# A decoder's cross-attention: the value products of two heads issued alternately into two halves of a bank

**Profiler page.** How to read it: one execution, slowest core, us unless ns; L and a number is a source line. 1 busy time by engine, 2 the same in 40 slices (tenths; PEclk the granted TensorE clock), 3 DMA queues, 4 the chain that set the end, 5 groups by cost and what they waited for, 6 DMA issues and landing times.

```text
span 1039.3 us, 15675 instructions
## 1 busy us (share of the span) xinstructions
PE 968.4 (93%) x4480; PEld 618.4 (60%) x4480; DVE 676.8 (65%) x2301; ACT 493.1 (47%) x1578; POOL 197.7 (19%) x319
## 2 busy tenths in 40 slices
PE   6889888888779999999999999999999999999996
PEld 4444444445534867777777768875555555675553
DVE  3999999998875445454544454225777777636675
ACT  2777877774643034444444443014555656613221
POOL 1443334441120281000000000112222222010000
PEclk9999999998969999999999999999999999999998
DMA  9400000000020000010101000011000000000000
GB/s 322 166 10 0 10 0 10 0 1 1 22 81 1 1 16 31 16 30 15 30 15 30 15 15 1 1 51 51 1 1 0 0 0 0 1 1 1 5 11 26
DMA packets 8917, 25.69 MB, mean 25 GB/s; under 512 B 1872, under 2 KB 4304, under 8 KB 8016
## 3 DMA queue, kind: packets, MB, share of 16 engines
q1 hardware_dynamic: 8880, 25.24, 7.1%
HBM read 24.18 MB, written 1.05 MB: 24 GB/s over the span
## 4 chain that ended last, share of the span: by engine, by line
PE 75%; DVE 16%; issue 6%; ACT 1%; DMA 1%; POOL 1%; DVEq 1%; SPq 0%; POOLq 0%; ACTq 0%
PE bank L838 11%; PE bank L1274 7%; PE bank L1067 6%; PE bank L844 5%; PE bank L884 5%; PE bank L1051 5%; PE bank L457 4%; PE bank L1039 3%; PE bank L1059 3%; DVE nmax L561 3%; PE bank L1074 3%; PE bank L786 3%; PE bank L876 3%; PE bank L862 3%; PE bank L776 2%
## 5 line engine op out<-in xcount | busy, mean ns | idle before, releaser
L838 PE MATMUL bank<-xT,wD 128*128 128x512 f32 x256 | 120.1, 593 | 1.1 <-ACT att L927 1.1
L286 POOL TENSOR_SCALAR vareps<-mv 128x1 f32<-128x1 f32 x48 | 13.3, 277 | 549.8 <-DVE mv L268 461.7
L987 DVE COPY big<-bank 128x256 f32 (+1 forms) x64 | 27.2, 425 | 103.6 <-PE bank L877 103.4
L934 ACT ACTIVATE E<-E,nmax 128x128 f32<-128x128 f32 (+1 forms) x128 | 57.1, 447 | 77.5 <-DVE nmax L970 77.5
L561 DVE TENSOR_REDUCE nmax<-bank 128x2 f32<-128x512 f32 x128 | 87.4, 683 | 5.9 <-PE bank L457 5.8
L516 ACT ACTIVATE csg<-bank,nmax 128x256 f32<-128x256 f32 x128 | 59.5, 469 | 36.8 <-DVE nmax L561 36.8
L1274 PE MATMUL bank<-big,xT 128*128 128x512 f32 x160 | 72.6, 596 | 0.0
L295 ACT COPY xT<-bank 128x256 f32<-128x256 f32 x32 | 11.9, 372 | 123.6 <-PE bank L241 123.6
L1140 ACT COPY PT<-bank 128x512 f32<-128x512 f32 x64 | 37.5, 585 | 68.9 <-PE bank L1059 68.9
L1067 PE MATMUL bank<-PT,kvtok 128*64 128x256 f32 x256 | 68.9, 392 | 0.7 <-ACT PT L1140 0.7
L457 PE MATMUL bank<-rope_t,PT 128*128 128x512 f32 x128 | 67.8, 611 | 1.2 <-issue 1.2
(11 more groups left out here) (221 smaller groups left out, 2224.2 us busy)
## 6 DMA issues: line engine op xcount, KB each, us to landing
wD<-in_wD SPq DMA_DIRECT2D x16, 384.0 KB, 3.0
big<-in_wF SPq DMA_DIRECT2D x1, 2560.0 KB, 8.8
big<-in_woE SPq DMA_DIRECT2D x1, 2048.0 KB, 18.0
woD<-in_woD SPq DMA_DIRECT2D x1, 2048.0 KB, 7.4
xT<-in_xT SPq DMA_DIRECT2D x1, 1024.0 KB, 4.9
wqk<-in_wqk SPq DMA_DIRECT2D x4, 256.0 KB, 2.6
woD<-in_ctxtok SPq DMA_DIRECT2D x2, 512.0 KB, 7.4
big<-in_ctxT SPq DMA_DIRECT2D x1, 1024.0 KB, 7.9
```

What stands on the lines that cost most here:

```text
L838: ins = pe.matmul(bk[:, :], wD[par][:, c % 2, k, :], xT[:, k, (c // 2) * 512:(c // 2) * 512 + 512], start=(k == 0), stop=(k == KD - 1))
L934: ins = act.activation(E2[b % 2][:, c], E2[b % 2][:, c], ACT.Exp, scale=-1.0, bias=nmax[:, b, s:s + 1], accum_out=sums[:, b, s:s + 1])
```

**Old kernel.**

| | before |
|---|---|
| median of 3 runs | 1042.98 us (1042.36 to 1044.07) |
| span of the profiled execution | 1039.3 us |
| TensorE (PE) busy | 968.4 us, 93% |
| VectorE (DVE) busy | 676.8 us, 65% |
| ScalarE (ACT) busy | 493.1 us, 47% |
| GpSimd (POOL) busy | 197.7 us, 19% |
| share of the chain that ended last | PE 75%, DVE 16% |
| value products of the cross-attention, L1067 | 68.9 us, 256 instructions, from 715.5 to 916.9 us |
| granted TensorE clock, 716 to 920 us | 1.00 |

**Computes.**

```python
kv_c = kv @ W_kvc                      # latent, 64 wide, shared by all heads
q_c = q @ W_dq
...
scores = (jnp.einsum('bhqd,bkhd->bhqk', q_nope, k_nope) + jnp.einsum('bhqr,bkr->bhqk', q_rope, k_rope)) * scale
good = (k_ids <= qs) & (k_ids >= qs - LOOKBACK)
scores = jnp.where(good[:, None, :, :], scores, NEG)
attn = jax.nn.softmax(scores, axis=-1)
out = jnp.einsum('bhqk,bkhd->bqhd', attn, v).reshape(b, lq, H * HD)   # v = kv_c @ W_uv
return out @ W_o
```

**Modification.** The value products of a sequence's two heads, units 2b and 2b + 1, are no longer issued one unit after the other but together, in the even units, and alternately: key half 0 of head 0, of head 1, key half 1 of head 0, of head 1. For this the transposed tile has four buffers instead of two; the new two lie in the tile `att`, in columns that the stage doesn't use otherwise. The semaphores of the values count pairs of units.

```diff
@@ -111,6 +111,7 @@
         csg = sb("csg", [P, 1024])
         E4 = [E2[0][:, :], E2[1][:, :], csg[:, 0:512], csg[:, 512:1024]]
         PT = [sb(f"PT{i}", [P, 512]) for i in range(2)]
+        PE4 = [PT[0][:, :], PT[1][:, :], att[:, 5120:5632], att[:, 5632:6144]]
         PT0 = [att[:, i * 2048:(i + 1) * 2048].rearrange("p (j w n) -> p j w n", j=GRP, w=2) for i in (0, 1)]
         Kz = [a.rearrange("p (j w n) -> p j w n", j=GRP, w=2) for a in (att[:, 4096:6144], rope_t[:, :])]
         QK = PT
@@ -1060,12 +1061,13 @@
                                            E4[u % 4][:, s * SEQ + kt * P:s * SEQ + kt * P + P], ident[:, :])
                 ins.then_inc(S["e_tr"], 1)
 
-            def values(n, u):
-                b, x = u // 2, u % 2
-                pe.wait_ge(S["e_pt"], n + 1)
+            def values(n, b):
+
+                pe.wait_ge(S["e_pt"], n + 2)
                 for kt in range(2):
-                    ins = pe.matmul(bank[6 + b % 2][KVC * x:KVC * x + KVC, 0:SEQ], kvtok[:, 2 * b + kt, :],
-                                    PT[u % 2][:, kt * SEQ:(kt + 1) * SEQ], start=(kt == 0), stop=(kt == 1))
+                    for x in range(2):
+                        ins = pe.matmul(bank[6 + b % 2][KVC * x:KVC * x + KVC, 0:SEQ], kvtok[:, 2 * b + kt, :],
+                                        PE4[2 * (b % 2) + x][:, kt * SEQ:(kt + 1) * SEQ], start=(kt == 0), stop=(kt == 1))
                 ins.then_inc(S["e_pv"], 1)
 
             def mm(i, out):
@@ -1090,14 +1092,14 @@
                         score(p + 1, 1 - par, u - 6, n + 1)
                     if look and u < 6:
                         chunk(p + 1, 1 - par, u)
-                    if u > 0 or not first:
-                        values(n - 1, (u + 7) % 8)
+                    if u % 2 == 0 and (u > 0 or not first):
+                        values(n - 2, (u // 2 + 3) % 4)
                     turn(n, u)
                     if u in (5, 7) and not look:
                         mm(u // 2 - 2, bank[u // 2 - 2][:, 0:D]).then_inc(tails["E"]["out"], 1)
 
             e_loop(pe, body)
-            values(8 * PAIRS - 1, 7)
+            values(8 * PAIRS - 2, 3)
 
 
             def ahead(part):
@@ -1137,7 +1139,7 @@
                     if look and u in (2, 5):
                         absorbed(p + 1, 1 - par, u // 3)
                     act.wait_ge(S["e_tr"], n + 1)
-                    act.copy(PT[u % 2][:, :], bank[4 + u % 2][:, :]).then_inc(S["e_pt"], 1)
+                    act.copy(PE4[u % 4], bank[4 + u % 2][:, :]).then_inc(S["e_pt"], 1)
 
             e_loop(act, body)
             tail_act(act, "E")
@@ -1178,7 +1180,7 @@
             def out_evac(n, b):
 
                 dve.wait_ge(S["e_pv"], n + 1)
-                dve.tensor_copy(cT[:, ds((n // 2) * SEQ, SEQ)], bank[6 + b % 2][:, 0:SEQ]).then_inc(S["e_z"], 1)
+                dve.tensor_copy(cT[:, ds(n * SEQ, SEQ)], bank[6 + b % 2][:, 0:SEQ]).then_inc(S["e_z"], 1)
 
             def body(p, par, first, look):
                 for u in range(8):
@@ -1187,12 +1189,12 @@
                         unit_max(n + 1, (u + 1) % 8)
                     norm(n, u)
                     if u % 2 == 0 and not (first and u == 0):
-                        out_evac(n - 1, (u // 2 + 3) % 4)
+                        out_evac(4 * p + u // 2 - 1, (u // 2 + 3) % 4)
                     if look and u in (0, 1, 3, 4):
                         rope(p + 1, 1 - par, u, 2 * p + u // 3 + 1)
 
             e_loop(dve, body)
-            out_evac(8 * PAIRS - 1, 3)
+            out_evac(4 * PAIRS - 1, 3)
 
             def residual(i, bk, r):
                 return dve.tensor_tensor(r, bk[:, 0:D], xtok[:, i, :], ALU.add)
```

**Effect.** The kernel now needs 1.6% less time.

The changed kernel takes 1025.35 us (median of 4 runs, 1023.55 to 1027.55) against 1043.02 us before: a ratio of 0.984, 95% interval 0.982 to 0.987, or 17.7 us less.

The account below looks back on a forecast made before the run. TensorE was taken to set the cross-attention's pace; 34 us less TensorE work, with VectorE's load and waits holding periods near 20 to 20.5 us, would save about 26 us, giving 1017 us, range 1009 to 1029.

Parts of the forecast that it names:

- The reading behind it: Cross-attention value products: neighbouring passes on different halves run side by side, eight costing about 0.95 us instead of 2.02.
- The direction and the range: Whole kernel: faster by over 0.2% at chance 0.93, with 1017 us predicted and a range from 1009 to 1029.
- the levels behind it: Cross-attention, pair of heads: 22.3 us of TensorE plus about one 1.4 us wait before; periods of 20 to 20.5 after.
- What was given back: Cross-attention: of 34 us less TensorE work, about 26 us come through, some 3.2 us in each of eight periods.
- the projection chunk: Cross-attention TensorE: a chunk costs 0.43 us in six of eight units, within 22.3 us per pair of heads.
- the values come in bursts: Cross-attention: values come in even units alone while odd units' transposes wait for a scaling; no separate size given.
- VectorE's 1.4 us stretches: Cross-attention: VectorE's 1.4 us scaling wait, about once per pair of heads, cannot be hidden any longer after the change.
- The way to the other side: Value products: paired passes on one half hold back the next half's, nothing overlaps, transposes wait 3 us: 1046 us; slower: 0.03.
- The clock: Cross-attention: granted in full and TensorE stays mostly busy, so no change of clock was assumed.

**Why the prediction was right, and one step was not.**

**The main cause.** The value products of the two heads write different halves of the array's output, partitions 0 to 63 and 64 to 127, and issued next to each other their passes run side by side. The eight passes of two heads take 1.04 us where four of one head took 1.01; the busy time of these products fell from 68.9 to 34.7 us. The test: with both heads sent to the same half, and order, buffers and work kept, the eight passes took 1.87 us and the kernel 1053.8 us; with two halves in the same order it took 1027.9 us. Those 26 us are the use of the second half: the place that head 1 writes is all that differs. The reading behind it, from the fold's 64-wide products at 0.116 us a pass and the first attention's 16-wide ones in four quarters at 0.07, was right, and nearly so its size. The forecast set 0.95 us for eight passes against 2.02 and got 34 us less of TensorE; from their first start to the next line's they took 1.02 us, which makes 32 us. Busy time, which counts each group's overlap with its neighbours as well, fell by 34.2. The Trainium skill, in "TensorE: Matmul & The Clock Gate" (Why this matters for your kernels), says of outputs narrower than 128 that each should land in a column group of its own so that matmuls run at once; the trace agrees, at 1.04 us for eight passes.

**The direction and the range** held: 1017 us forecast with 1009 to 1029, and 1025.35 measured. The centre was 8 us too low, and the levels behind it were wrong: a pair of heads was put at some 23.7 us before and 20 to 20.5 after, and took 25.70 and 23.87. It was a difference that was forecast, so an error on both sides partly fell out of it; that was luck.

**What was given back was mis-sized.** The prediction let 34 us of TensorE shrink to 26 us of time; 17.7 were left. Two things were wrong in that step.

First, the projection chunk was counted at 0.43 us. Each f32 product is two passes, and the chain shows "x2" at 0.86 us for one chunk. With it a pair of heads needs 8 x 2.47 + 6 x 0.86 = 24.9 us of TensorE, not 22.3, and 20.9 after the change, not 18.1. The forecast period of 20 to 20.5 us was thus below what TensorE alone needs. This term is the same before and after, so by itself it doesn't change the saving; but it put TensorE's need after the change, at 18.1 us, next to VectorE's 17.5, where it was 20.9 against 18.2.

Second, the waits, which are what took the time back. That the values come in bursts, in even units, while the transposes of odd units wait for a scaling was named, but drowned in a sum about VectorE's total load, and that load was not the matter by itself: VectorE was busy 18.2 us of a pair before and after, of 25.70 and of 23.87 us. Of a pair's 23.87 us, 2.7 are TensorE's waiting, where it was 0.8: over eight pairs some 15 of the 32 us.

The waits lie in odd units, before the transposes. In the program VectorE copies the values out in even units, and behind it stand, in two even units of four, a rotary product, and in all of them the next maximum and the scaling that the odd unit's transposes need. Before, 1.01 us of value products stood just ahead of those transposes in every unit and covered part of this; grouped in even units, they leave the odd ones bare. The timeline shows it: the one wait of a pair grew from 0.78 to 1.75 us, and waits of 0.60 and 0.36 us appeared in two other odd units (the one of 0.60 in the last of the pair, where there is no projection chunk either). It comes from the grouping and not from TensorE having become faster: with two heads together on one half, where TensorE needs 24.3 us and VectorE has more time for the same work, the same three waits are 1.74, 0.60 and 0.35 us. Grouping alone, on one half, made the kernel 11 us slower than before (1053.8 against 1042.4 us). Spreading the two-half products over both units, with the copying out moved to the odd unit, won 5.4 us back (1019.9 us), although the products then take TensorE more time, 0.58 us for four passes instead of 1.02 for eight. Which of those two moves did it was not separated.

**VectorE's 1.4 us stretches** beside GpSimd's additions were expected to hurt more once TensorE had less to do. They cost 6 us before the change and 6 after (1036.85 and 1019.3 us with the additions cut to 8 columns), so the change is worth 17.6 us without them too. That part of the forecast fell.

**The way to the other side**, that a product's two passes on one half hold back the next half's, doesn't happen. Even with all four passes of a head ahead of the other head's the eight took 1.02 us, and the kernel 1027.9 us. So the alternation itself is worth 2.6 us at most, with intervals that overlap (0.982 to 0.987 with it, 0.982 to 0.989 without), and the execution profiled without it had 6 us in this stage at a granted clock of about 0.7. The gain needs both heads side by side in the stream, and hence both inputs ready at once with their four buffers, not this order.

The clock was not a factor between the kernel before and the changed one: it was granted in full in this stage in both (1.00 from 716 to 920 us).

**What to carry to other kernels.**

Where products have 64 output rows, issue those that go to different halves of the partitions close together; here it halved their cost, and their order within a group of eight passes made no difference that could be measured. Then look at what the grouping takes away: work that used to stand between a dependent engine's result and its next use. Where the trace shows TensorE waiting in every second unit, spread the grouped pairs in smaller pieces that still use both halves, and add up TensorE's need with both passes of each f32 product before forecasting a period.

**What the runs showed of the hardware.**

Passes on different halves begin together even when they are not neighbours in the program: with head 0's four passes all ahead of head 1's, two passes began at 786.73 us, two at 787.00, and eight were through in 1.02 us; on one half they started at 786.92, 787.19, 787.40 and 787.62 and eight took 1.87. A row of the trace doesn't name the half; that the two which begin together are on different halves is concluded from the one-half run, where no two began closer than 0.2 us. The Trainium skill, in "TensorE: Matmul & The Clock Gate" (Part 3, The mechanism), says that matmuls start in strict program order. The measurement decides: over different halves, four passes of one head did not hold back the other's.

Passes on one half are a little cheaper in a row of eight than in fours: 1.87 us for eight against twice 1.01, from the first start to the next line's.

VectorE's scaling of 256 columns takes 0.35 us, and up to 1.43 where it runs into GpSimd's additions; with the additions cut to 8 columns the longest was 0.56 us and the sum fell from 59.5 to 40.8 us. The Trainium skill, in "SBUF — State Buffer" (SBUF: two separate sides), describes a port pair that the two engines share as an exclusive lock; the trace agrees with an instruction that waits out the other's: in the changed kernel a scaling ran from 789.54 to 790.97 us and GpSimd's addition beside it from 789.54 to 790.81. That the port pair is the reason was not tested by itself.
